# Adaptive-norm attention block on one core: a second pair of stacks cleared by DMA, GpSimd kept quiet early, repeated maxima matmuls and new orders

**Profile.** The page is one execution under the profiler, slowest core; times in us unless marked ns, Lnnn a source line. Parts: engine busy times, 40 slices in busy tenths (PEclk is TensorE's granted clock), DMA queues, the critical chain, the costliest instruction groups (busy, mean ns, idle before and its releaser), DMA issues.

```text
span 206.0 us, 4344 instructions
## 1 busy us (share of the span) xinstructions
PE 189.2 (92%) x1383; PEld 87.9 (43%) x1384; DVE 166.5 (81%) x682; ACT 131.7 (64%) x260; POOL 87.2 (42%) x209
## 2 busy tenths in 40 slices
PE   6699999798789989999999999999999999969893
PEld 6465523343223323243343342464435434257771
DVE  2558967979999999999999999999999623145374
ACT  4215012766869785887987889787989686230651
POOL 5780030445563264455683463573543805003000
PEclk9859955889999999999999999999999999979999
DMA  5200426423100021320003330000000000000005
GB/s 159 96 0 25 146 93 191 126 92 108 56 0 2 6 73 66 96 88 6 3 19 102 105 103 6 0 7 4 0 6 0 2 5 0 0 0 5 0 25 178
DMA packets 14047, 10.29 MB, mean 50 GB/s; under 512 B 3004, under 2 KB 13756, under 8 KB 14012
## 3 DMA queue, kind: packets, MB, share of 16 engines
q1 hardware_dynamic: 12280, 9.28, 14.2%
q10 hardware_dynamic: 1744, 0.72, 1.3%
HBM read 2.36 MB, written 1.05 MB: 17 GB/s over the span
## 4 chain that ended last, share of the span: by engine, by line
PE 59%; DVE 27%; ACT 4%; issue 3%; DMA 2%; ACTq 1%; POOL 1%; POOLq 0%; DVEq 0%
DVE ps_max L575 17%; PE ps_out L826 13%; PE ps_exp L807 8%; PE ps_max L788 7%; PE ps_shared L890 4%; PE ps_max L776 4%; DVE negm L575 3%; PE ps_shared L855 3%; PE ps_shared L886 3%; ACT Pr L404 2%; DMA wmod_sb<-in_wmod 2%; PE ps_shared L860 2%; PE ps_shared L739 2%; PE ps_shared L869 2%; PE ps_max L901 2%
## 5 line engine op out<-in xcount | busy, mean ns | idle before, releaser
L575 DVE CUSTOM_DVE_ANT_0 ps_max<-ps_max,mask 128x512 f32<-128x512 f32 (+3 forms) x256 | 116.3, 526 | 5.1 <-PE ps_max L788 4.5
L404 ACT ACTIVATE Pr<-ps_exp 128x512 f32<-128x512 f32 x160 | 88.7, 597 | 23.9 <-PE ps_exp L807 21.9
L374 POOL TENSOR_SCALAR_AFFINE_SELECT Pr<-Pr 128x256 f32<-128x256 f32 (+1 forms) x96 | 44.5, 495 | 43.5 <-ACT Pr L404 43.4
L807 PE MATMUL ps_exp<-Qst,Kst 64*128 64x128 bf16 (+3 forms) x256 | 51.7, 304 | 4.0 <-ACT Pr L404 3.4
L788 PE MATMUL ps_max<-Kst,Qst 64*128 64x384 bf16 (+3 forms) x240 | 48.6, 311 | 2.1 <-DVE negm L575 1.6
L826 PE MATMUL ps_out<-Pr,Vst 128*18 128x128 f32 (+3 forms) x512 | 44.2, 437 | 0.3 <-issue 0.3
L575 DVE DVE_READ_ACCUMULATOR2_ANT negm<- 128x1 f32 x256 | 36.2, 141 | 0.0
L807 PEld LDWEIGHTS ps_exp<-Qst,Kst 64*128 64x128 bf16 x256 | 16.0, 94 | 36.4 <-ACT Pr L404 29.5
L788 PEld LDWEIGHTS ps_max<-Kst,Qst 64*128 64x128 bf16 x240 | 15.3, 95 | 25.5 <-DVE negm L575 15.8
L363 POOL CAST mparts<-negm 128x16 bf16<-128x16 f32 x16 | 3.5, 219 | 37.1 <-DVE negm L575 37.1
L826 PEld LDWEIGHTS ps_out<-Pr,Vst 128*18 128x18 f32 x512 | 10.0, 96 | 15.2 <-issue 12.8
(11 more groups left out here) (150 smaller groups left out, 233.5 us busy)
## 6 DMA issues: line engine op xcount, KB each, us to landing
Qst<-parts_sb SPq DMA_DIRECT2D x47, 64.0 KB, 2.1
Kst<-parts_sb SPq DMA_DIRECT2D x45, 64.0 KB, 2.1
out<-Pr SPq DMA_DIRECT2D x8, 128.0 KB, 1.8
x_sb<-in_x SPq DMA_DIRECT2D x3, 256.0 KB, 4.6
ffn_wT<-in_ffn SPq DMA_DIRECT2D x1, 512.0 KB, 4.1
wmod_sb<-in_wmod SPq DMA_DIRECT2D x1, 256.0 KB, 5.0
Qst<-mrow ACTq DMA_DIRECT2D x16, 12.0 KB
w_qkv<-in_wqkv SPq DMA_DIRECT2D x1, 192.0 KB, 4.5
```

The costliest lines, as they stand in the source:

```text
L374: last = nc.gpsimd.affine_select(out=blocks, in_=blocks, compare_op=ALU.is_ge, fill=0.0, base=0, pattern=[[0, blocks.shape[1]], [1, P]], c ...
L404: nc.scalar.activation(Pr[:, g % 2, k], ps_exp[n % 2][:], ACT.Exp, scale=SCALE).then_inc(exp_drained, 1)
L575: last = nc.vector.tensor_tensor_reduce(out=pb[:, c0:c0 + w], in0=pb[:, c0:c0 + w], in1=mask[:, S - w:S], scale=-1.0, scalar=-MASKED, op0= ...
L807: last = nc.tensor.matmul(ps_exp[n % 2][:, c0:c0 + w], Kst[head_rows(h), b % 2, (h0 + h) // 2, P * j:P * (j + 1)], Qst[head_rows(h), b % 2 ...
```

**Old kernel.**

| what | value |
|---|---|
| time, median of 2 runs | 207.74 us (207.6 to 207.87) |
| the profiled execution's own time | 207.71 us |
| its span | 206.0 us |
| TensorE matmul busy | 189.2 us (92%) |
| VectorE busy | 166.5 us (81%) |
| ScalarE busy | 131.7 us (64%) |
| GpSimd busy | 87.2 us (42%) |
| VectorE's maxima instructions (line 575) | 116.3 us and 36.2 us, 256 of each |
| chain of waits, shares | TensorE 59%, VectorE 27%, ScalarE 4% |

**Computes.**

```python
mod = (silu(c) @ wmod).reshape(4, 6, 1, -1)                 # sa, ca, ga, sb, cb, gb
ga, gb = (2*(g >= 0) - 1) * maximum(abs(g), 0.25)           # for both gates
h = layernorm(x) * (1 + ca) + sa
# causal attention, per head
score = einsum('bhqd,bhkd->bhqk', Q, K) / sqrt(8) + mask
score = exp(score - max(score, -1))
out = einsum('bhqk,bhkd->bhqd', score / sum(score, -1), V)
x = x + ga * (merge_heads(out) @ WO)
h = layernorm(x) * (1 + cb) + sb
# a gated recurrence over the 4 batch entries, step by step
ft, it = sigmoid(xt @ wf.T + c @ uf.T + bf), sigmoid(xt @ wi.T + c @ ui.T + bi)
c = ft * c + it * tanh(xt @ wc.T + c @ uc.T + bc)
h = tanh(einsum('tbi,oi->tbo', h, wo) + c_final @ uo.T + bo)
return x + gb * h
```

**Patch.** The two constant rows of the second pair of stacks (for batch entries 1 and 3) are copied by four DMAs from the first pair; GpSimd's eight memsets of the second pair go. GpSimd's constants start only when VectorE has scaled batch entry 0. The first weight of the modulation is issued second on SyncE's queue in place of third on ScalarE's, the second one ahead of batch entry 1's input. VectorE scales batch entry 0 before it reads the modulation. The unread matmuls after the maxima banks go; in their place three unread matmuls of 32 rows follow each of the first nine banks (FILL), and 39 extra passes over chosen later banks compute the same result again into the same place (REPEATS). Two more unread transposes run at the start and one more ahead of the first layer norm's transposes. All four orders are new. A path for scaling on ScalarE is written but no entry of the orders uses it.

```diff
@@ -34,8 +34,10 @@
 HL = HR // NLOAD
 CW = 32
 VW = DK + 1
-CLEARS = 4
-WARM = {"first": 17, "lnT1": 3, "hT": 5}
+WARM = {"first": 19, "lnT1": 4, "hT": 5}
+FILL = {0: 2, 1: 3, 2: 2, 3: 3, 4: 3, 5: 0, 6: 0, 7: 0, 8: 0}
+REPEATS = {10: 2, 11: 2, 12: 1, 13: 1, 21: 1, 22: 2, 23: 2, 24: 2, 25: 2, 26: 2, 27: 2, 28: 2, 29: 1, 30: 1, 31: 1, 32: 1,
+           38: 1, 39: 1, 40: 1, 41: 1, 42: 1, 60: 2, 61: 2, 62: 2, 63: 2, 81: 1}
...
 PE_ORDER = order("""
-mod lnT1 mod2 k k0 q0 q max*2 v lnT1 max*10 q max maxT max*3 k max*2 exp max exp max exp max exp*2 max*3 maxT v exp max*2 exp
-max exp max exp*2 max*2 exp*3 max*2 exp max exp max maxT exp pv exp*2 max*3 pv exp*2 pv max*2 exp pv exp lnT1 max*2 exp max
...
-pv*2 exp max exp attnT max*2 exp*2 pv exp*2 lnT2 wo exp*2 pv*3 maxT exp*2 gate_f gate_c exp*2 gate_i exp*2 pv exp*2 lnT2 pv
-exp*2 pv*2 outT exp*2 gate_f gate_i pv*4 gate_c
+mod lnT1 mod2 q k0 q0 k max*2 lnT1 max*10 q max*2 maxT max*2 k v max*2 exp max exp max exp max exp v exp max exp max*2 exp
+maxT max exp max*3 exp max exp*3 max exp max exp max exp max exp max maxT exp max*2 pv*2 exp*2 max*2 pv exp max pv exp max
...
+attnT gate_i exp max exp max wo exp*2 pv max exp*2 lnT2 pv exp*2 pv*2 maxT exp*2 gate_f gate_c exp*2 gate_i exp*2 pv exp*2
+lnT2 pv exp*2 outT pv*2 exp*2 gate_c gate_f pv*4 gate_i
 """)
 ACT_ORDER = order("""
-silu ones_k lnT1 k q0 mid_k q mid_q v lnT1 load q maxT mid_q k exp*3 bias mid_k exp*2 maxT exp*11 maxT exp*3 diag exp v exp
...
-""")
+silu ones_k lnT1 q q0 mid_q k mid_k lnT1 diag load q maxT k mid_q v exp*2 mid_k exp*4 maxT exp*8 v exp*3 maxT exp*9 maxT
...
+""", {"apply1": 1})
 DVE_ORDER = order("""
-stat1 silu mod apply1 stat1 mod2 k k0 apply1 lo_k q max*2 lo_q max*11 q max*7 k max*14 stat1 max*3 apply1 max*5 stat1 max*4 q
-max*6 apply1 max*2 k max*18 k max*2 ga max*8 q max*25 norm max*23 norm max*2 wo max stat2 max*8 wo apply2 max*9 stat2 max*5
...
+stat1 silu apply1 mod stat1 mod2 q k0 apply1 lo_q k max*2 lo_k max*11 q max*3 k max*17 stat1 max*9 apply1 max*10 q max*5 k
+max*5 stat1 max ga max apply1 max*9 k max*13 q max*21 norm max*25 wo max norm max*9 stat2 max*2 wo max*2 apply2 max*6 norm
...
 """)
 POOL_ORDER = order("""
-rstd1 consts clear rstd1 clear*2 v_clear max_parts clear max_parts lo_q lo_k mask*2 max_parts mask rstd1 mask max_parts mask
...
-max_parts mask rstd2 mask*3
+rstd1 consts rstd1 v_clear max_parts*2 lo_k lo_q mask*2 max_parts halve_u mask rstd1 mask max_parts mask*2 max_parts mask*2
...
 """, {"lo_q": 1, "lo_k": 1})
...
-MAXES_TO_EXP, MAXES_TO_PV = ([w[0] for w in PE_ORDER if w[0] in ("max", kind)].index(kind) for kind in ("exp", "pv"))
 SHARED_AT = {w: n for n, w in enumerate([w for w in PE_ORDER if w[0] in SHARED] + LAST_SHARED)}
 
+SCALED_BY_ACT = [(kind[-1], b) for kind, b in ACT_ORDER if kind in ("apply1", "apply2")]
...
         rstd = sb("rstd", [P, 2, 2, NT])
+        shift = sb("shift", [P, 2, 2, NT])
...
+        rows_set = sem("rows_set")
...
-        ln_tile, ln_stats, ln_rstd, ln_z = (sem(n) for n in ("ln_tile", "ln_stats", "ln_rstd", "ln_z"))
+        ln_tile, ln_stats, ln_rstd = (sem(n) for n in ("ln_tile", "ln_stats", "ln_rstd"))
+        ln_z = [sem("ln_z0"), sem("ln_z1")]
...
@@ -268,17 +272,20 @@
         @block.sync
         def _(sp):
             sp.dma_start(x_sb[:, 0, 0:2], x[0, 0:2 * P].rearrange("(i p) d -> p i d", p=P)).then_inc(x_in[0], 16)
+            sp.dma_start(wmod_sb[:, 0:2 * D], wmod[:, 0:2 * D]).then_inc(wmod_in, 16)
             sp.dma_start(w_first[:], wfirst).then_inc(w_first_in, 16)
             sp.dma_start(w_qkv[:], wqkv).then_inc(w_in, 16)
+            sp.dma_start(wmod_sb[:, 2 * D:6 * D], wmod[:, 2 * D:6 * D]).then_inc(wmod2_in, 16)
             sp.dma_start(x_sb[:, 1], x[1].rearrange("(i p) d -> p i d", p=P)).then_inc(x_in[1], 16)
-            sp.dma_start(wmod_sb[:, 2 * D:6 * D], wmod[:, 2 * D:6 * D]).then_inc(wmod2_in, 16)
             sp.dma_start(wo_sb[:], WO[:, :]).then_inc(wo_in, 16)
+            sp.wait_ge(qst_clear, 1)
+            sp.wait_ge(kst_set, 1)
+            for st in (Qst, Kst):
+                for row in (NSLOT, NSLOT + 1):
+                    sp.dma_start(st[row:P:RSTEP, 1], st[row:P:RSTEP, 0]).then_inc(rows_set, 16)
             for n in range(NLOAD * B):
                 b, c = divmod(n, NLOAD)
-                if c == 0 and b < 2:
-                    sp.wait_ge(qst_clear, 1 + CLEARS * b)
-                    sp.wait_ge(kst_set, 1 + CLEARS * b)
-                elif c == 0:
+                if c == 0 and b >= 2:
                     sp.wait_ge(exp_filled, NBANK * GB * (b - 1))
                     sp.dma_start(Qst[MAX_ROWS, b % 2], Qst[ZERO_ROWS, b % 2]).then_inc(stack_in[b % 2][0], 16)
                 if n == 0:
...
@@ -325,24 +332,26 @@
                     m = NORMS.index((kind[-1], n))
                     pool.wait_ge(ln_stats, m + 1)
                     link(nc.gpsimd.tensor_scalar(rstd[:, m % 2, 0], meanvar[:, m % 2, :, 1], EPS, None, ALU.add))
-                    nc.gpsimd.tensor_tensor(out=rstd[:, m % 2, 1], in0=rstd[:, m % 2, 0], in1=m_half[:],
-                                            op=ALU.pow).then_inc(ln_rstd, 1)
+                    if NORMS[m] in SCALED_BY_ACT:
+                        nc.gpsimd.tensor_scalar(shift[:, m % 2, 0], meanvar[:, m % 2, :, 0], -1.0, None, ALU.mult)
+                        link(nc.gpsimd.tensor_tensor(out=rstd[:, m % 2, 1], in0=rstd[:, m % 2, 0], in1=m_half[:], op=ALU.pow))
+                        nc.gpsimd.tensor_tensor(out=shift[:, m % 2, 1], in0=shift[:, m % 2, 0], in1=rstd[:, m % 2, 1],
+                                                op=ALU.mult).then_inc(ln_rstd, 1)
+                    else:
+                        nc.gpsimd.tensor_tensor(out=rstd[:, m % 2, 1], in0=rstd[:, m % 2, 0], in1=m_half[:],
+                                                op=ALU.pow).then_inc(ln_rstd, 1)
                 elif kind == "v_clear":
 
                     nc.gpsimd.memset(Vst[:, :, :, :, 1:3], 0.0)
                     nc.gpsimd.memset(Vst[:, :, :, :, 0:4:3, DK:VW], 1.0).then_inc(v_ones, 1)
                 elif kind == "consts":
 
+                    pool.wait_ge(ln_z[0], NT)
                     link(nc.gpsimd.memset(mparts[:], 0.0))
                     link(nc.gpsimd.memset(mask[:], 0.0))
                     nc.gpsimd.tensor_copy(ident_b[:], ident[:])
                     nc.gpsimd.affine_select(out=mask[:], in_=mask[:], compare_op=ALU.is_ge, fill=MASKED, base=S - P,
                                             pattern=[[-1, S]], channel_multiplier=1).then_inc(consts_made, 1)
-                elif kind == "clear":
-
-                    heads = slice(n * HR // CLEARS, (n + 1) * HR // CLEARS)
-                    nc.gpsimd.memset(Qst[:, 1, heads].rearrange("p h s -> p (h s)").bitcast(F32), 0.0).then_inc(qst_clear, 1)
-                    nc.gpsimd.memset(Kst[:, 1, heads].rearrange("p h s -> p (h s)").bitcast(F32), TWO_ONES).then_inc(kst_set, 1)
...
             act.dma_start(x_sb[:, 0, 2:4], x[0, 2 * P:4 * P].rearrange("(i p) d -> p i d", p=P)).then_inc(x_in[0], 16)
             act.dma_start(c_cols[:], c).then_inc(c_in, 16)
-            act.dma_start(wmod_sb[:, 0:2 * D], wmod[:, 0:2 * D]).then_inc(wmod_in, 16)
             nc.scalar.preload_act_table(ACT.Exp)
...
+                    act.wait_ge(rows_set, 16 * 4)
                     b, h = n // GB, HG // 2 * (n % GB)
                     act.dma_start(Qst[MAX_ROWS, b % 2, h:h + HG // 2, :], mrow[:, n % 2]).then_inc(mrow_stored[n % 2], 16)
...
@@ -735,7 +752,7 @@
                     pe.wait_ge(ident_made, 1)
                 pb = take_shared("lnT" + which, n)
                 for i in range(NT):
-                    pe.wait_ge(ln_z, NT * m + i + 1)
+                    pe.wait_ge(ln_z[m % 2], NT * (m // 2) + i + 1)
...
@@ -761,6 +778,7 @@
                 if kind == "max" and n < NBANK:
 
                     if n == 0:
+                        pe.wait_ge(consts_made, 1)
                         for op in range(2):
                             pe.wait_ge(first_copied[op], 1)
                     if n >= 3:
@@ -775,23 +793,25 @@
                             pe.wait_ge(strip_done, strips_done)
                         last = nc.tensor.matmul(pb[:, c0:c0 + w], q_first[rows, P * i:P * (i + 1)], k_first[rows, 0:w], start=True, stop=True)
                     last.then_inc(max_filled, 1)
+                    if n in FILL:
+                        rows = slice(CW * FILL[n], CW * FILL[n] + CW)
+                        for _ in range(3):
+                            nc.tensor.matmul((ps_out, None, *ps_exp)[FILL[n]][:], ident_b[rows], mask[rows], start=True, stop=True)
                     continue
                 if kind == "max":
 
                     g, k = divmod(n, NBANK)
                     b, h0 = g // GB, HG * (g % GB)
                     if k == 0:
+                        pe.wait_ge(rows_set, 16 * 4)
                         wait_stacks(pe, b, h0 // (2 * HL))
                     pe.wait_ge(max_drained, n - 2)
```

(66 more changed lines are left out.)

**Outcome.** Run time went down by 2.8%.

The changed kernel takes 201.75 us, median of 11 runs (199.87 to 202.78); the kernel before, beside it, 207.97 us. The ratio is 0.9718, with a 95% interval of 0.9666 to 0.9771: some 6 us, or 2.8%, faster. The profiled execution took 202.59 us with a span of 200.8 us (206.0 before). A ratio is formed without the executions that took over 1.5% longer than the fastest of their kernel, while medians and ranges hold those too.

The account below looks back on a forecast made before the run. VectorE's row maxima were taken to set the pace from about 35 us on. From 207.7 us, 1.6 (scaling), 1.0 (clock) and 1.5 (holes) came off and 0.3 (late banks) was added: 203.9 us, range 200.8 to 207.0.

Parts of the forecast that it names:

- Earlier scaling: At the front, scaling batch entry 0 before the modulation with GpSimd quiet ends 1.8 us earlier; 1.6 us counted.
- The clock at the front: TensorE, full but granted 0.50 from 10 to 15 us, could return up to 2.5 us; 1.0 us counted.
- Fills and repeats: VectorE's 2.8 us of holes from 25 to 35 us: 1.5 us counted won, 0.3 us lost to late banks.
- The same VectorE work after the change: From about 35 us VectorE's row maxima set the pace, work unchanged; gains come from earlier start and fewer holes.
- The copies by DMA: DMA copies of the second stacks' constant rows are off the path; the GpSimd time they free does not limit.
- The way to be slower: Front clock stays 0.50, late repeated banks hold VectorE up some 3.5 us: 209.6 us; slower by over 2%: 0.05.

Follow-up runs that it names:

- the front alone on the old orders: Kernel before plus early modulation weights, batch entry 0 scaled first, GpSimd's constants held, two and one more unread transposes; 204.85 us against 207.72, ratio 0.9825.

**Why the prediction was right on the whole, and where its steps missed.**

The kernel went from 207.97 to 201.75 us. The main cause is that VectorE's first maximum starts 4.6 us earlier, at 14.41 in place of 19.02 us: 2.8 us of that is TensorE's clock at the front, the rest an input that is scaled and transposed 1.8 us earlier. The unread matmuls behind the first maxima banks keep it from being lost again. With gaps put back into TensorE's unread work at the start, and nothing else changed, the kernel took 204.22 us; without the unread matmuls behind the maxima banks and the repeated banks it took 205.49 us. What the new orders add is not settled.

The prediction was 203.9 us. The direction and the two sources (front and clock) were right, but not all of their sizes. That the result lies in the range, 200.8 to 207.0 us, owes something to its width: the centre was 2.1 us off, mostly by one term.

**Earlier scaling, counted as 1.6 us.** The prediction took it that scaling batch entry 0 ahead of the modulation, with GpSimd quiet, brings the path forward. ScalarE starts on the transposed input at 8.01 in place of 9.82 us, 1.8 us earlier, so the size was right. The reason was only partly right. With scaling first and the quiet constants undone and the early weight kept, the scaling took 1.25 us, not the 1.83 us of before, and the modulation did not hold it up. Two of the four executions (200.13 and 200.41 us) were no slower than the whole change; the other two (203.98 and 204.06 us) were, and the profiled one of these had its clock at 0.50 from 10 to 12 us. In that one ScalarE started on the transposed input at 8.21 us, so the two steps are worth some 0.2 us on this path once the weight is early; whether they help to keep the clock is not settled. With the weight late again and the rest of the change kept, TensorE waited 0.39 us for it and ScalarE started on the transposed input at 9.14 us, in an execution that also had the lower clock; the kernel took 202.87 us (200.31 to 203.60), so the weight's share is not settled either. Beside the scaling's 1.83 us before stood GpSimd's memsets of the second stacks, which the change removes; that they lengthened it is an argument from the two traces, not tested alone.

**The clock at the front, counted as 1.0 us.** This is the term that was mis-sized most. From the start of the transposed input to the first maxima bank on TensorE it took 7.6 us before (9.82 to 17.42) and 4.8 us after (8.01 to 12.81): 2.8 us. The same five unread transposes took 1.31 us before, where the granted clock was 0.50 (1.2 GHz), and 0.74 us after, where it was 1.00 (2.4 GHz). The prediction saw up to 2.5 us between 10 and 15 us and counted 1.0, because more warming need not hold the clock. In this execution it did: TensorE was listed as busy without a gap from 1.61 to 16 us. With 13 and 0 unread transposes in place of 19 and 4, TensorE stood still for 0.64 and 0.74 us, the same transposes took 1.31 us again, and the first maximum came 2.95 us later. Whether the gaps or the smaller number of transposes did this is not parted. But the prediction's caution was not baseless: with the front alone on the old orders and no gap listed, the profiled execution had 1.31 us too, and ten executions took 201.87 to 207.06 us.

**Fills and repeats, counted as 1.5 us less 0.3 us.** The fills are the three unread matmuls behind each of the first nine maxima banks, the repeats the extra passes over later banks. The term stood for VectorE's holes between 25 and 35 us, where the clock before was 0.58 and then 0.50. Against the kernel before, with all else that changed there, less was won: 0.7 us over the first group and 0.1 us from its end to the end of group 15. But without them the front's gain would in good part be lost again: 205.49 us in place of 201.75, with the clock at 0.50 from 20 to 30 us. The prediction did not tell the two parts apart. With the fills alone and no repeats the kernel took 200.7 us, ratio 0.9608 (0.9510 to 0.9706), and the clock was 1.00 to 35 us; so the fills do it there. The repeats cost about what was set aside for them or more (130.7 us from the end of group 0 to that of group 15 with them, 129.65 without, one execution each), but the intervals of the two ratios overlap, so their price is not settled.

**"The same VectorE work after the change."** The prediction held that VectorE sets the pace from about 35 us on with unchanged work, so that fewer holes are time won. This step failed. VectorE's waits for maxima banks up to 60 us fell from 4.1 to 1.0 us, but from the end of group 0 to that of group 15 the time did not shrink (130.8 and 130.7 us): VectorE's idle time there fell by 2.1 us and its busy time rose by 2.0 us (126.0 to 128.0). The layer norms' scalings, which stand elsewhere in the new orders, some of them beside GpSimd's work, took 1.6 us more. An addition that moved into the stretch (0.7 us) is balanced by a product that left it (0.7 us).

**The copies by DMA.** The prediction put them off the path. No run took them out of the change alone. A kernel with the early loads and scaling and the fills, but with GpSimd's memsets, the old orders and no repeats, took 200.07, 202.59, 204.92 and 205.19 us. In its profiled execution (202.59 us) the end of group 15 came at 155.13 us, against 153.12 us in the change. So the new orders, the copies or the repeats may bring some 2 us by then; which of them, and whether they do, is not settled.

**The way to be slower**, a time of 209.6 us because the clock stays at 0.50 and the repeats hold VectorE up, did not come about: the granted clock was 1.00 from 5 to 160 us, and the projections' durations show the full rate too (1.02 us in place of 1.92 for the first).

**What to carry to other kernels.**

Where an engine is the limit for most of a kernel, look for what delays its first instruction: here 4.6 of 5.2 us of span were won before the first maximum. Read TensorE's clock off the same matmul at two places in time, and try to fill short gaps ahead of a chain of dependent fp32 projections: with gaps of 0.64 and 0.74 us put back the kernel lost some 2.5 us. Look at several executions, since the same front on the old orders gave times from 201.87 to 207.06 us, and the one with a trace (206.46 us) had no gap listed. A saved wait in the middle is worth only what the reordered neighbours do not take back, so check the span between two fixed milestones and not the wait. A whole span can hide a loss: the change and the kernel with the gaps put back differ by 2.2 us at the end of the last group's maxima and by 0.6 us in span, and behind those maxima the first had its clock at 0.88 for 14 us and the second at 1.00.

**What the runs showed of the hardware.**

The granted clock can read 1.00 while TensorE runs at its lower rate. In the kernel with the gaps put back, the row for 8 to 14 us reads 1.00 throughout, yet the five transposes take 1.31 us and the first projection 1.91 us, as at 0.50 in the kernel before, and 0.74 and 1.02 us in the changed kernel. The Trainium skill, page "TensorE: Matmul & The Clock Gate", section "Seeing it yourself", warns that the recorded clock events have been observed to be unreliable and should be cross-checked; this trace agrees. What decides in which execution the full rate comes early is not settled by these runs: the front of the change on the old orders, with no listed gap, had 1.31 us in its profiled execution, and the same front with the fills 0.74 us.

A TensorE listed as busy does not keep its clock: without the fills it was busy for 4.94 of 5 us from 20 to 25 us, with 32-row fp32 matmuls ahead of them, and the clock was 0.50. With three bf16 matmuls on another 32 rows after each of the first nine banks, and no repeats, it was 1.00 to 35 us. They ran beside the fp32 ones (in the changed kernel the first of them starts at 12.82 us and the bank's fp32 matmul at 12.81), and the stretch from the first maximum to the end of the group got no longer: 8.03 us with them, 9.07 without.

VectorE's scaling of one 128x128 tile took 335 to 345 ns in the middle of the kernel before and 334 to 677 ns after. The longest group of four in the changed kernel stands beside GpSimd's diagonal masks (timeline):

```profile
69.29 1.77 DVE L646 TENSOR_SCALAR z_sb<-x_sb,meanvar,rstd 128x128 f32<-128x128 f32 x4
69.60 1.38 POOL L383 TENSOR_SCALAR_AFFINE_SELECT Pr<-Pr 128x512 f32<-128x512 f32 x3
```

Four took 1.77 us there, and 1.10 us at 12.17 us. The Trainium skill, page "SBUF — State Buffer", section "Who interferes with whom", states that tensor_scalar on VectorE can take the port pair that it shares with GpSimd, and that the second to start then waits; the longer times beside GpSimd's work agree with that. No run here moved these scalings alone.
